# Probabilities times v as one fp32 product, threefold weights made on chip, and a new order of steps

### Which function is being tuned?

```python
# x, ctx: (128, 64, 128) fp32; 16 heads of 8; 16 experts, 4 chosen for each token; widths all 128
def xattn(q, k, v, mask, wq, bq, wk, bk, wv, bv):
    qp = q @ wq.T + bq
    kp = k @ wk.T + bk
    vp = v @ wv.T + bv
    # (B, S, H*Dh) -> (B, H, S, Dh)
    scores = jnp.einsum('bhqd,bhkd->bhqk', qh, kh) / np.sqrt(Dh)
    scores = scores - 10000.0 * (1.0 - mask[:, None, None, :])
    attn = jax.nn.softmax(scores, axis=-1)
    out = jnp.einsum('bhqk,bhkd->bhqd', attn, vh)
    ...

def ffn(h, gate_w, expert_bias, w1, w2, w3, sw1, sw2, sw3):
    logits = h @ gate_w.T
    _, sel = lax.top_k(logits + expert_bias, TOP_K)
    rw = softmax(take_along_axis(logits, sel))     # scattered into g (T, E)
    routed = sum over e of g[:, e:e+1] * swiglu(h, w1[e], w2[e], w3[e])
    return swiglu(h, sw1, sw2, sw3) + routed

x = x + tanh(g_xattn) * xattn(layernorm(x), ctx, ctx, mask, ...)
x = x + tanh(g_ffn) * ffn(layernorm(x), ...)
```

### Which lines change?

1. The exponential is taken once, into fp32. `prob_h`, `prob_l`, `v_h`, `v_l`, and with them the steps `p_rest`, `v_high` and `v_rest`, are gone. `pv` is one fp32 product for each pair of heads, its stationary operand the fp32 probabilities; VectorE writes v with its bias straight into the fp32 layout that `pv` reads (`v_b`), in two pieces.
2. `wk3` and `wq3` are no longer loaded. `wk` comes in a DMA of its own, first on ScalarE's queue, and VectorE copies it threefold (`wk_thrice`); ScalarE does the same for `wq` (`wq_thrice`).
3. The ring of probabilities has 6 buffers in place of 4.
4. ORDER is written anew in full. Two stretches of it stand below, the start and the part with the second half of the attention; the rest is moved about in the same manner, with the same steps.

```diff
-RING = 4
+RING = 6
...
-PACK_SPLIT = sum(PACK_B[n] for n in ("wq3", "bq3", "head", "tanh_in", "wv", "bv"))
+
+UNREAD = GROUPS * 96
...
-    ("load_ctx", 0), ("load_mask", 0), ("ln1_stats", 0), ("load_x", 0), ("k_fast", 0), ("ln1_scale", 0), ("mask", 0),
-    ("ln1_stats", 1), ("ln1_stats", 2), ("v", 0), ("xT", 0), ("q_fast", 0), ("load_ctx", 1), ("bias_v", 0),
-    ("router", 0, 6), ("v", 1), ("xT", 1), ("v_high", 0), ("w_rest", 0), ("v_rest", 0), ("q_high", 1), ("q_slow", 1),
-    ("k_slow", 1), ("scores", 0), ("w_high", 0), ("load_pack", 0), ("load_x", 1), ("k_high", 1), ("k_slow", 2),
-    ("w_high", 1), ("scores", 1), ("v_high", 1), ("v_rest", 1), ("xT", 2), ("w_rest", 1), ("k_high", 2),
-    ("scores", 2), ("q_high", 2), ("scores", 3), ("ln1_scale", 1), ("q_slow", 2), ("load_x", 2), ("v", 2),
-    ("maxT", 0), ("p_rest", 0), ("load_w", 0), ("load_ctx", 2), ("st", 0), ("st", 1), ("v_sum", 0), ("p_rest", 1),
-    ("v_sum", 1), ("scores", 4), ("scores", 5), ("p_rest", 2), ("st", 2), ("load_pack", 1), ("mask_out", 0),
-    ("load_w", 1), ("scores", 6), ("diag", 0), ("mask_in", 0), ("load_w", 2), ("max_out", 0), ("q_rest", 1),
-    ("ln1_scale", 2), ("scores", 7), ("st", 3), ("k_rest", 1), ("pv", 0), ("maxT", 1), ("max", 0), ("pv", 1),
...
+    ("load_mask", 0), ("wk_thrice", 0), ("ln1_stats", 0), ("load_ctx", 0), ("load_x", 0), ("mask", 0),
+    ("ln1_scale", 0), ("load_ctx", 1), ("load_x", 1), ("ln1_stats", 1), ("load_pack", 0), ("load_pack", 1),
+    ("ln1_stats", 2), ("k_fast", 0), ("wq_thrice", 0), ("load_x", 2), ("xT", 0), ("mask_out", 0), ("q_fast", 0),
+    ("v", 0), ("ln1_scale", 1), ("v", 1), ("xT", 1), ("k_slow", 1), ("k_slow", 2), ("load_w", 0), ("load_w", 1),
+    ("bias_v", 0), ("q_slow", 1), ("k_high", 1), ("k_high", 2), ("q_high", 1), ("scores", 0), ("scores", 1),
+    ("w_high", 0), ("w_high", 1), ("diag", 0), ("load_ctx", 2), ("v_sum", 0), ("v_sum", 1), ("load_w", 2), ("xT", 2),
+    ("q_high", 2), ("scores", 2), ("scores", 3), ("mask_in", 0), ("k_rest", 1), ("ln1_scale", 2), ("max_out", 0),
+    ("q_rest", 1), ("exp", 0), ("max", 0), ("max", 1), ("max", 2), ("exp", 1), ("q_slow", 2), ("maxT", 0),
+    ("k_stack", 1), ("pick", 0), ("max", 3), ("v", 2), ("st", 0), ("st", 1), ("st", 2), ("exp", 2), ("q_stack", 1),
...
+    ("scores", 14), ("scores", 15), ("x2T", 1), ("st", 8), ("x1", 2), ("norm", 2), ("norm", 3), ("x2_high", 0),
+    ("st", 9), ("logits", 0), ("up1", 0), ("maxT", 3), ("pv", 8), ("pv", 9), ("x1", 3), ("st", 10), ("max_in", 1),
+    ("ln2_stats", 1), ("st", 11), ("max", 12), ("max", 13), ("max", 14), ("max", 15), ("up3", 0), ("st", 12),
+    ("pv", 10), ("pv", 11), ("x2_rest", 0), ("x2_rest", 1), ("st", 13), ("w_rest", 2), ("load_w", 3), ("gateT", 0),
+    ("max_out", 2), ("router", 0, 0), ("st", 14), ("st", 15), ("w2_load", 0), ("max_in", 2), ("pv", 12), ("pv", 13),
+    ("ln2_scale", 1), ("spread", 0), ("spread", 1), ("x2_high", 1), ("x1", 4), ("up1", 1), ("neg", 3), ("x1", 5),
+    ("router", 0, 1), ("router", 0, 2), ("router", 0, 3), ("exp", 8), ("exp", 9), ("pv", 14), ("pv", 15),
+    ("max_out", 3), ("exp", 10), ("max_in", 3), ("exp", 11), ("w_rest", 3), ("router", 0, 4), ("gexp", 0),
+    ("norm", 4), ("spread", 2), ("exp", 12), ("up1", 2), ("exp", 13), ("exp", 14), ("exp", 15), ("up1", 3),
+    ("spread", 3), ("spread", 4), ("router", 0, 5), ("router", 0, 7), ("gate_out", 0), ("x1", 6), ("norm", 5),
+    ("silu", 0), ("up1", 4), ("norm", 6), ("up1", 5), ("spread", 5), ("ln2_stats", 2), ("spread_out", 0), ("down", 0),
+    ("up3", 1), ("x2T", 2), ("up3", 2), ("up3", 3), ("spread_out", 1), ("silu", 1), ("gating", 1), ("spread_out", 2),
+    ("gate_store", 0), ("up1", 6), ("x2T", 3), ("down", 1), ("down", 2), ("x1", 7), ("silu", 2), ("ln2_scale", 2),
+    ("logits", 1), ("hid", 0), ("spread_out", 3), ("norm", 7), ("gating", 2), ("gating", 3), ("ln2_stats", 3),
...
-            probs, probs_h, probs_l = (attention_sb(n, [128, RING, 512], dt)
-                                       for n, dt in (("probs", F32), ("probs_h", F16), ("probs_l", F16)))
-            prob, prob_h, prob_l = ([m[:, i, :] for i in range(RING)] for m in (probs, probs_h, probs_l))
+            probs = attention_sb("probs", [128, RING, 512], F32)
+            prob = [probs[:, i, :] for i in range(RING)]
...
+        def threefold(w):
+
+            return w.rearrange("p (g i) -> p g i", g=GROUPS).unsqueeze(2).to_broadcast([128, GROUPS, TERMS, 32])
...
-                    at, landed = ((slice(0, PACK_SPLIT), d_pack_b), (slice(PACK_SPLIT, pack_b.shape[1]), d_pack_c))[n]
-                    sp.dma_start(pack_b_s[:, at], pack_b[:, at]).then_inc(landed, 16)
+                    a, b, landed = ((0, PACK_WK, d_pack_b), (PACK_WK + DIM, pack_b.shape[1] - UNREAD, d_pack_c))[n]
+                    sp.dma_start(pack_b_s[:, a:b], pack_b[:, UNREAD + a:UNREAD + b]).then_inc(landed, 16)
...
                 if step == "k_fast":
 
-                    pe.wait_ge(d_pack_a, 16)
+                    pe.wait_ge(c_wk3, 1)
                     pe.wait_ge(d_ctx[0], 16)
                     for g in range(GROUPS):
-                        pe.matmul(take(K_BANKS[g], k3_lo, g + 1)[0:96, 0:width(PROJ[0])], wk3[:, 96 * g:96 * g + 96],
+                        pe.matmul(take(K_BANKS[g], k3_lo, g + 1)[0:96, 0:width(PROJ[0])], wk3[:, g, :, :].rearrange("p r i -> p (r i)"),
                                   ctx_s[:, cols(PROJ[0])], start=True, stop=True).then_inc(k3_mm, 1)
                 if step == "q_fast":
...
                 if step == "pv":
 
                     t, half = divmod(n, 2)
-                    p = proj_of(t // QTILES)
-                    pe.wait_ge(v_hi, p + 1)
-                    pe.wait_ge(v_lo, 2 * (p + 1))
+                    pe.wait_ge(v_sum, 2 * (proj_of(t // QTILES) + 1))
                     pe.wait_ge(z_ones, 1)
-                    pe.wait_ge(p_lo, n + 1)
                     pe.wait_ge(p_exp, n + 1)
                     if half == 0:
                         take(out_bank(t), o_norm, t + 1)
                     for r in range(PAIRS // 2):
                         pair = PAIRS // 2 * half + r
                         dst = bank[out_bank(t)][:, pair * 2 * VCOLS:(pair + 1) * 2 * VCOLS]
-                        hi, lo = (m[n % RING][:, r * 128:(r + 1) * 128] for m in (prob_h, prob_l))
-                        pe.matmul(dst, hi, v_h[:, t, pair, :], start=True, stop=False)
-                        pe.matmul(dst, hi, v_l[:, t, pair, :], start=False, stop=False)
-                        last = pe.matmul(dst, lo, v_h[:, t, pair, :], start=False, stop=True)
+                        last = pe.matmul(dst, prob[n % RING][:, r * 128:(r + 1) * 128], v_b[:, t, pair, :],
+                                         start=True, stop=True)
                     last.then_inc(pv_mm, 1)
                 if step == "x2T":
                     pe.wait_ge(ln2_x2[n], 1)
...
-            act.dma_start(pack_a_s[:, :], pack_a).then_inc(d_pack_a, 16)
+            act.dma_start(wk, pack_b[:, UNREAD + PACK_WK:UNREAD + PACK_WK + DIM]).then_inc(d_wk, 16)
+            act.dma_start(pack_a_s[:, :], pack_a[:, UNREAD:]).then_inc(d_pack_a, 16)
...
+                if step == "wq_thrice":
+
+                    act.wait_ge(d_pack_b, 16)
+                    act.activation(wq3[:, :, :, :], threefold(wq), ACT.Copy).then_inc(c_wq3, 1)
...
-                if step == "v_high":
-                    part = PROJ[n]
-                    act.wait_ge(z_v, 2)
-                    act.wait_ge(v_sum, n + 1)
-                    for b in range(2):
-                        last = act.activation(v_view(v_h, tile_slice(part), b), v_rows(tile_slice(part), b), ACT.Copy)
-                    last.then_inc(v_hi, 1)
...
                 if step == "exp":
                     act.wait_ge(st_mm, n + 1)
 
-                    after(act, p_lo, n + 1 - RING)
-                    act.activation(prob[n % RING][:, :], bank[st_bank(n)][:, :], ACT.Exp, scale=SCALE)
                     after(act, pv_mm, n + 1 - RING)
-                    act.activation(prob_h[n % RING][:, :], bank[st_bank(n)][:, :], ACT.Exp, scale=SCALE).then_inc(p_exp, 1)
+                    act.activation(prob[n % RING][:, :], bank[st_bank(n)][:, :], ACT.Exp, scale=SCALE).then_inc(p_exp, 1)
...
+                if step == "wk_thrice":
+
+                    dve.wait_ge(d_wk, 16)
+                    dve.tensor_copy(wk3[:, :, :, :], threefold(wk)).then_inc(c_wk3, 1)
...
                     dve.wait_ge(c_bv, 1)
-                    dve.scalar_tensor_tensor(
-                        v_s[:, tile_slice(part), :], bank[V_BANKS[n]][:, 0:width(part)].rearrange("p (t d) -> p t d", d=DIM),
-                        tanh_s[:, 0:1], bv_s[:, :].unsqueeze(1).to_broadcast([128, len(tiles(part)), DIM]),
-                        ALU.mult, ALU.add).then_inc(v_sum, 1)
+                    dve.wait_ge(z_v, 2)
+                    for b in range(2):
+                        rows = slice(64 * b, 64 * b + 64)
```

(104 more changed lines are left out.)

79 lines of the change are left out of this document (6 added, 73 removed).

### What did one profiled run look like?

How to read it: one execution, slowest core, us unless ns; L and a number is a source line. 1 busy time by engine, 2 the same in 40 slices (tenths; PEclk the granted TensorE clock), 3 DMA queues, 4 the chain that set the end, 5 groups by cost and what they waited for, 6 DMA issues and landing times.

```text
span 149.2 us, 2623 instructions; the slowest of 8 cores (145.1 to 149.2 us)
## 1 busy us (share of the span) xinstructions
PE 123.3 (83%) x793; PEld 68.2 (46%) x793; DVE 99.8 (67%) x280; ACT 91.3 (61%) x168; POOL 89.5 (60%) x92
## 2 busy tenths in 40 slices
PE   5948596927347559988799999999999999999982
PEld 1626355614224535433454444346545455555541
DVE  0197888787676976877647589984266874496632
ACT  3224384449599968999998836353556577454320
POOL 8815049506669659779899863336367585919300
PEclk9985555585555555579999999999999999999999
DMA  4696801425340000035039500000999800000004
GB/s 126 129 281 166 244 24 48 107 96 173 92 143 8 0 4 0 7 102 203 13 103 332 127 4 0 0 0 9 133 349 269 369 11 0 0 0 2 0 4 141
DMA packets 8591, 14.25 MB, mean 96 GB/s; under 512 B 1114, under 2 KB 6362, under 8 KB 7938
## 3 DMA queue, kind: packets, MB, share of 16 engines
q1 hardware_dynamic: 8434, 13.82, 32.0%
q10 hardware_dynamic: 144, 0.26, 0.6%
HBM read 12.64 MB, written 1.38 MB: 94 GB/s over the span
## 4 chain that ended last, share of the span: by engine, by line
PE 60%; ACT 13%; DVE 13%; DMA 7%; issue 4%; SPq 1%; POOL 0%; ACTq 0%
PE bank L516 10%; PE bank L517 9%; PE bank L518 9%; PE bank L502 6%; DMA x_s<-in_x 4%; PE bank L497 3%; PE bank L499 3%; PE bank L498 3%; DMA q_diag<-maxT_s 3%; ACT q_diag L717 3%; DVE row_max L969 3%; PE bank L538 2%; ACT probs_h L730 2%; ACT probs L728 2%; PE bank L562 2%
## 5 line engine op out<-in xcount | busy, mean ns | idle before, releaser
L1112 POOL TENSOR_TENSOR silu_g<-silu,gate_b 128x512 f32<-128x512 f32 x32 | 41.1, 1293 | 24.0 <-ACT silu L770 16.5
L770 ACT ACTIVATE silu<-bank 128x512 f32<-128x512 f32 x34 | 20.3, 598 | 12.0 <-PE bank L518 10.1
L516 PE MATMUL bank<-x_h,w_h 128*128 128x512 f16 x68 | 26.4, 389 | 0.3
L518 PE MATMUL bank<-x_l,w_h 128*128 128x512 f16 x68 | 26.3, 386 | 0.0
L517 PE MATMUL bank<-x_h,w_l 128*128 128x512 f16 x68 | 26.3, 386 | 0.0
L1095 POOL TENSOR_TENSOR probs_l<-probs,probs_h 128x512 f16<-128x512 f32 x16 | 18.2, 1154 | 9.7 <-ACT probs_h L730 9.6
L782 ACT ACTIVATE gated_h<-bank 128x512 fp32r<-128x512 f32 x22 | 13.1, 597 | 16.1 <-DVE bank L1022 15.6
L1022 DVE TENSOR_TENSOR bank<-silu_g,bank 128x512 f32<-128x512 f32 x22 | 15.2, 692 | 8.7 <-POOL silu_g L1112 5.2
L1031 DVE TENSOR_TENSOR gated_l<-bank,gated_h 128x512 fp32r<-128x512 f32 x22 | 15.2, 690 | 7.2 <-ACT gated_h L782 6.9
L594 PE MATMUL bank<-q_diag,k_stack 100*64 100x256 f16 x64 | 8.3, 366 | 7.0 <-DMA q_diag<-maxT_s 4.8
L1089 POOL TENSOR_TENSOR w_l<-gate_b,w_h 128x640 f16<-128x640 f32 (+2 forms) x8 | 9.6, 1214 | 6.4 <-ACT w_h L700 6.3
(11 more groups left out here) (132 smaller groups left out, 254.7 us busy)
## 6 DMA issues: line engine op xcount, KB each, us to landing
gate_b<-gate_scr SPq DMA_DIRECT2D x4, 1024.0 KB, 11.0
gate_b<-gate_scr SPq DMA_DIRECT2D x2, 768.0 KB, 10.4
w_s<-in_w2T SPq DMA_DIRECT2D x1, 1088.0 KB, 5.4
gate_b<-in_w1T SPq DMA_DIRECT2D x2, 320.0 KB, 4.2
gate_b<-in_w3T SPq DMA_DIRECT2D x2, 320.0 KB, 4.7
gate_b<-gate_scr SPq DMA_DIRECT2D x1, 512.0 KB, 7.8
out_dram<-x_s SPq DMA_DIRECT2D x4, 128.0 KB, 1.9
q_stack<-q_scr SPq DMA_DIRECT2D x3, 128.0 KB, 3.1
```

Of the source, the lines that this page charges most:

```text
L516: pe.matmul(dst[:, :], hi[:, w, :], x2_h[:, at], start=True, stop=False)
L518: pe.matmul(dst[:, :], hi[:, w, :], x2_l[:, at], start=False, stop=True).then_inc(done, 1)
L770: act.activation(silu[n % 2][:, :], bank[h_bank(n, 0)][:, :], ACT.Silu).then_inc(f_silu, 1)
L1112: pool.tensor_tensor(silu_g[n % GATING][:, :], silu[n % 2][:, :], gate_b[:, e, :], ALU.mult).then_inc(f_sgate, 1)
```

### How long did it take before?

| | us |
|---|---|
| kernel before, median of 2 runs | 149.6 (148.98 to 150.22) |
| the profiled execution: its own time | 151.11 |
| its span on the slowest core | 149.2 |
| spans of the 8 cores | 145.1 to 149.2 |
| PE busy in the span | 123.3 (83%) |
| DVE busy | 99.8 (67%) |
| ACT busy | 91.3 (61%) |
| POOL busy | 89.5 (60%) |

### What happened to the run time?

Change in run time: +13.1%.

| | before | after |
|---|---|---|
| time, median, us | 149.57 (148.98 to 150.22) | 169.54 (167.91 to 170.53) |
| ratio to before, 95% interval | | 1.131 (1.127 to 1.135) |
| span of the profiled core, us | 149.2 | 168.2 |
| mean granted clock, median core of either die | 0.860, 0.860 | 0.799, 0.800 |
| records of the products with v on TensorE | 192 | 128 |

A forecast was written before the change was run, and what follows sets the result against it. ScalarE was taken as the fullest engine in the attention from 40 to 75 us, TensorE after the change. 149.6 - 3.5 (attention) - 1 (start) + 0.5 (order) = 145.6 us, between 141 and 150.5.

The forecast's parts named there:

- the price of the product on TensorE: Attention: fp32 product 0.38 against 0.31 us before, 64 products, 4 to 6 us more TensorE time in all.
- The step of ScalarE: Attention, 40 to 75 us: ScalarE fullest; second exponential's removal takes 7.3 us off it there, about 3.5 us gained.
- The start: Kernel start: 0.39 MB fewer repeated weights to load, less a copy of half a microsecond, about 1 us gained.
- The order: New step list: 0.5 us added for new waits that could not be read.
- The rival: Attention at half clock: fp32 loads nearer 300 ns add 15 us of products, time 154 us; chance of slower 0.15.

### Why was the prediction wrong?

**The cause of the outcome.** One fp32 product of 34 columns for each pair of heads takes TensorE 2 x 222 = 444 ns; the three fp16 products that it replaces take 3 x 28 = 84 ns. Over 64 pairs that is 28.6 against about 7.1 us of TensorE, 21.5 us more, and the time went from 149.6 to 169.5 us. TensorE's idle time changed only from 25.9 to 22.6 us, so the added work found almost no gap to hide in. Other kernels show it. The changed kernel in the old order took 170.6 us, and the old kernel with the copies alone 149.2. With four narrow fp16 products for each pair in place of the fp32 one (8.1 us of TensorE) the changed kernel took 149.1 us. With sixteen (27.8 us) it took 164.7: by ratios, 17 of the 20 us are there again with nothing but TensorE time of the same length.

**The clock is in that price.** The 222 ns hold at 1.2 GHz, where TensorE ran under all these products on the slowest core. In the old order some of them ran at 2.4 GHz on another core, and there they started 107 to 111 ns apart, so a pair takes about 0.22 us. At that clock all 64 pairs would take about 14 us, an estimate, and not 28.6. The three fp16 products hardly gain from the clock, 28 to 26 ns each. In that execution the clock of the core with the early rise (82 us) was up 14 us before that of the slowest (96 us), and their spans were 161.0 and 169.1 us. No run kept the clock high under all the fp32 products, so what they would have cost the kernel then stays open.

**The remainder.** From the kernel with sixteen fp16 products (ratio 1.103) to the changed one (1.131) there are 4 us left. The two differ in the type and in the clock: 0.92 of full speed on average against 0.80, since in the changed kernel the clock stays at 1.2 GHz until about 90 us. That the low clock makes these 4 us is likely: an expert product of 512 columns takes 0.43 us there instead of 0.22, and all work of TensorE but the products with v takes 117.0 us (145.6 less 28.6) against 110.2 (138.0 less 27.8) in the kernel with sixteen. But no run separates it from the type. Dense columns put beside each fp32 product did not lift the clock; that kernel took 181.2 us.

**The step that failed: the price of the product on TensorE.** The prediction put 4 to 6 us for it, where 21.5 were measured, with 0.31 us for the three fp16 products of a pair and 0.38 for the fp32 one. It took the mean length of a weight-load record, 104 ns, for the pace of fp16 loads, and 190 ns for fp32. The measured paces are 28 and 222 ns, so a pair costs 0.084 and 0.444 us. The first error is the large one: the fp16 matmul records are 190 ns long and start 28 ns apart, so about seven of them overlap, while the fp32 load records, 332 ns long, start 222 apart. The second has to do with the clock: 190 ns is the length of a fp32 load record at 2.4 GHz (192 where the products with v ran at that clock), and the prediction used it for a stretch that it expected, rightly, to stay at 1.2. A warning stood in the table of groups: the three fp16 lines, 6.5, 6.4 and 6.4 us busy, cover the same 7 us and may not be added to 19.

The Trainium skill, "TensorE: Matmul & The Clock Gate", section "Weight-path perf modes — Fast Weight Load (FWL) and DoubleRow", says that loads of 128 weights that are not fp32 are read in four parallel chunks of 32 columns, and that fp32 gets none of this. With the P / 1.2 ns for P columns of its section "LDWEIGHTS (loading the stationary operand)" that makes an estimate of 27 ns for fp16, while the measured gain of about two times that the first section states would make 53. In the trace such products, each with its load, start 28 ns apart at 1.2 GHz and 26 at 2.4. That agrees with the first and rules out the second. But it does not show that the load sets the pace, since at 1.2 GHz the 34 columns take about 29 ns by themselves (34/512 of 0.43 us, an estimate). For the two load records of a fp32 product a plain load would make 107 ns each; the trace has 107 to 111 at 2.4 GHz, which agrees, and 222 at 1.2, twice that, where the measurement decides. The Trainium skill, "Trainium Kernel Development and Optimization", section "Performance Expectations", names the busy share of the weight loads as a better measure of TensorE than that of the matmuls, since these are pipelined. Here the weight loads grew by 20.7 us, from 68.2 to 88.9, the matmuls by 22.3, and the time by 20.0.

**The step of ScalarE, also wrong.** The prediction took ScalarE, busy 32.3 of the 35 us from 40 to 75, for the bound there, and counted 3.5 us as gained when the second exponential went. With that exponential and the subtraction gone and the product at its old price, in the old order, the kernel took 151.2 us, 1.0% (0.2 to 1.9) above before. In the new order, with four fp16 products for each pair, it took 149.1, 1.2% (0.8 to 1.5) below before: 1.7 us for everything together, and so 3.5 in neither. The exponentials did stand in the chain of waits before, for 6.0 of the 40 us from 36 to 76. In the old order without the second one they stood there for 0.6, and the chain went through the queries' round trip by DRAM, the row maxima and the normalisation instead, as long as before.

**The start.** 1 us was expected of 0.39 MB less to load, by the copies. Alone they brought 0.3% (0.6 to -0.05), not to be told from nothing.

**The order.** The prediction gave it 0.5 us for waits that could not be read. No harm of it was seen: with the fp32 product the ratio is 1.131 in the new order and 1.142 in the old; with narrow fp16 products (four in the new order, three in the old) it is 0.988 and 1.010. With the three full fp16 products, the second exponential and the subtraction put back in the new order the kernel took 168.4 us, but for another reason: TensorE was idle for 41 us, and its products waited 10.3 us for GpSimd's subtraction, for which that order has no place.

**The rival.** The prediction's strongest way to a slower kernel, fp32 loads of nearer 300 ns that fill TensorE at half clock, was named rightly and priced too low, at 154 us with 15 us of added products, since it too started from 104 ns for a fp16 load. The test for that figure was at hand before the result, in the trace of the kernel before: the starts of four successive records.

**My first explanation after the result fell too.** I held that the few columns of each product kept the clock low and that this was the loss. Few columns in fp16, four products of 34 for each pair, ran in 149.1 us, and dense columns beside the fp32 products made the kernel slower. The clock counts in another way, in the length of each fp32 product.

### What carries over to other kernels?

Price a pipelined TensorE instruction by the distance between the starts of successive records, never by the mean length of one, and never add the busy times of lines that alternate; take the windows of one tile instead. With 128 stationary columns and 34 moving ones, a pair of heads took 444 ns as one fp32 product, almost all of it under weight loads (28.1 of 28.6 us), and 84 ns as three fp16 ones. One fp32 product cost as much here as sixteen fp16 ones at 1.2 GHz, and as eight or nine at 2.4: splitting into three fp16 terms was the cheap way at either clock. Take a price from records at the clock that the stretch will have. Before counting a gain from an engine that looks full, ask what the chain would go through without it; here 9 us less of ScalarE and 24 us less of GpSimd were worth nothing in the old order.

### What did the runs show of the hardware that was not expected?

- Records of fp16 products with a fresh load of 128 columns started 28 ns apart at 1.2 GHz, and 26 ns apart at 2.4 GHz (before, from 69.28 to 69.56 us: eleven steps in 0.28 us). The clock hardly matters to them. It matters to fp32 ones: they started 214 to 222 ns apart at 1.2 GHz, and 107 to 111 at 2.4 (the changed kernel in the old order, core 0, from 82 to 87 us).
- In the changed kernel TensorE was busy from 40 to 50 and from 70 to 90 us without a gap and still ran at 1.2 GHz, while fp32 products took much of it. With sixteen fp16 products for each pair the clock was at 2.4 GHz throughout 40 to 50 us, with TensorE busy for 8.1 of the 10. A TensorE that shows as busy all the time is no sign that its clock is high. Why the fp32 stretches stay low, even with 416 more fp16 columns for each product, no run settled.
